# Last layers of a four-layer chain on one core: norms on VectorE, routing in one go, tile buffers in the residual's home, scatters first, one word per tile read

## The chip, the cores and the metric

One core of a Trainium2 chip runs the whole program. The metric is the time of one execution on the device in microseconds. The kernel before took 426.09 us (median of three runs, 423.87 to 426.32).

## The reference

The input is x, 16 sequences of 128 tokens and 128 features, in float32. Four layers follow each other. Layer 0 is an adapter with a norm, layer 1 is attention of 16 heads and a feed-forward of 512, layer 2 is a feed-forward whose weights belong to the sequence's own expert. Layer 3, which the change is mostly about, is this:

```python
mu = x.mean(-1, keepdims=True)
var = x.var(-1, keepdims=True)
h = (x - mu) * jax.lax.rsqrt(var + 1e-05) * ln_g + ln_b
m_t = h.mean(1, keepdims=True)
v_t = h.var(1, keepdims=True)
h_norm = (h - m_t) * jax.lax.rsqrt(v_t + 1e-08)
...
h = h_norm * gamma[:, None, :] + beta[:, None, :]
h_flat = h.reshape(-1, D)
probs = jax.nn.softmax(h_flat @ router_w, axis=-1)
gates, idx = jax.lax.top_k(probs, TOPK)
gates = gates / gates.sum(-1, keepdims=True)
...
hid = jax.nn.relu(jnp.einsum('nd,edf->nef', h_flat, exp_w1) + exp_b1)
eout = jnp.einsum('nef,efd->ned', hid, exp_w2) + exp_b2
y = jnp.einsum('ned,ne->nd', eout, combine)
return x + y.reshape(x.shape)
```

There are 8 experts and each token goes to its best two; `combine` holds the two gates.

## The kernel before

The sequences are worked on in four groups of four (n = 0 to 3), 512 tokens each. Each engine has its own list of calls, written out by hand, and semaphores join them; there is no planner. What an engine does next is therefore fixed by its list, and a call that waits holds up everything behind it on that engine.

After attention the feed-forward of layer 1 runs group by group (`ff_hidden`, `ff_out`, the residual `residual3`), then layer 2 (`turn_x3`, `l2_hidden`, `l2_out`, with `spread4` and `norm4` on VectorE). Layer 3 of a group is a chain through several engines:

- VectorE: `spread_l3` gathers mean and variance of each token. `shift_l3` makes the shift. The square root's inverse is either one power on GpSimd (`power`, for the norms listed in POWERS) or eleven small VectorE instructions (`rsqrt`, lines 1157 to 1167).
- ScalarE: `norm_l3` applies scale and shift, four activations.
- TensorE: `turn_x4` transposes so that tokens lie along the free axis. ScalarE: `x4_turned` reads that from PSUM and applies gain and offset.
- VectorE: `spread_token` and `shift_token`, the norm over tokens; ScalarE: `token_norm` applies it.
- TensorE: `router` makes the logits, `turn_back` transposes back; ScalarE: `rows_turned` copies the rows to `hrow` with their home row beside them.
- VectorE: `pick` finds the two experts, TensorE: `ranks` counts tokens before each one, VectorE: `find_places` makes the row of each token, `weigh_gates` the gates. GpSimd: `scatter` writes the rows to `x_rows` in HBM by indirect DMA, 8 per group.

Groups 0 and 1 are batch 0, groups 2 and 3 are batch 1. After two groups, `list_counts` and `list_tiles` (VectorE, one partition) make a table of NT = 23 tiles of 128 rows, each of one expert, so there are 46 tiles. Per tile:

- SP (`load_tile`, lines 386 to 400): reads the expert's number from the table, loads `exp_pack` of that expert (first weight and both biases, 322 KB), reads the row's number, loads 128 rows of `x_rows` (64.5 KB). The buffers are NW = 8 deep; before tile t it waits for the output of tile t - 8.
- TensorE: `turn_tile`, `tile_hidden`, `tile_out`; ScalarE: `tile_turned`, `tile_relu`; VectorE: `tile_target`, `tile_out` (adds the second bias, writes one of NY = 4 buffers); GpSimd sends the tile's rows to `y_home` in HBM.

TensorE turns tile t + 2 and makes the hidden layer of tile t + 1 before it makes the output of tile t. The pieces of layer 3 for groups 2 and 3 are put between the tiles of batch 0 on each engine by `if t == ...` lines. SP waits for scatters 0 and 1 before the rows of tile 0, and for scatters 2 and 3 before those of tile 23. Results come back by `load_results(g)`, `combine` adds the two gated rows per token to the residual, and `store(g)` writes the group. `store(0)` and `store(1)` stand in SP's list ahead of and behind the last tile's load.

## Time and profile before

| what | us |
|---|---|
| median of three runs | 426.09 |
| the profiled execution's own time | 428.58 |
| its span in the trace | 426.3 |
| TensorE matmuls busy | 334.2 (78%) |
| VectorE busy | 227.1 (53%) |
| ScalarE busy | 205.6 (48%) |
| GpSimd busy | 192.4 (45%) |

All times in the trace count from the start of the span. TensorE is the busiest engine, but that is an average over stages: attention ends near 190 us, layers 1 and 2 fill the time to 266 us, the tiles run from 280 to 412 us, and the rest is the way back of the results. Which wait ends last has to be read for each stage from the timelines. Idle time of an engine that others don't wait for costs nothing.

### The profile page before, as it was taken

The page shows a single profiled execution, that of the slowest core. Times are in us where ns is not written, and L with a number is a line of the kernel's source. Part 1 is how long each engine was busy: PE and PEld are TensorE (multiplying, and loading weights), DVE is VectorE, ACT ScalarE, POOL GpSimd, SP SyncE. Part 2 cuts the span into 40 slices and gives each one's busy share as a digit, 9 for nine tenths or more (in the row PEclk, how much of TensorE's full clock was granted, in tenths as well). Part 3 has the DMA queues.
Part 4 walks back from the last instruction along what each step waited for, and adds up shares of the span by engine and source line. Part 5 has one row for each costly group of instructions (what it writes and reads, how often), then busy time and mean ns, then how long its engine had stood idle before and what let it go on. Part 6 is the DMA issues. An engine that isn't in the chain of part 4 may idle for free.

```text
span 426.3 us, 9524 instructions
## 1 busy us (share of the span) xinstructions
PE 334.2 (78%) x2838; PEld 268.2 (63%) x2838; DVE 227.1 (53%) x1343; ACT 205.6 (48%) x558; POOL 192.4 (45%) x209
## 2 busy tenths in 40 slices
PE   3998766999899898978958999077889528959840
PEld 3475533666666575737944999077889528859840
DVE  5479946878979889413173528953334201111504
ACT  1322682554545454562846674147755405645620
POOL 7032350878888884104020467104447754332530
PEclk9999998999999999999996989569999959998995
DMA  7999910253434780430039112466567236787715
GB/s 237 393 416 413 412 49 1 100 198 120 181 116 184 301 254 17 135 139 1 2 109 358 75 40 83 109 184 168 138 175 201 89 93 198 196 236 196 212 44 148
DMA packets 34365, 71.62 MB, mean 168 GB/s; under 512 B 4235, under 2 KB 20747, under 8 KB 32012
## 3 DMA queue, kind: packets, MB, share of 16 engines
q1 hardware_dynamic: 31820, 65.89, 47.3%
q0 software_dynamic: 2496, 5.13, 3.5%
q8 instruction: 24, 0.39, 0.4%
q14 instruction: 25, 0.20, 0.2%
HBM read 55.59 MB, written 15.42 MB: 167 GB/s over the span
## 4 chain that ended last, share of the span: by engine, by line
DVE 34%; PE 32%; issue 10%; SPq 8%; DMA 5%; ACT 5%; POOL 3%; DVEq 0%; POOLq 0%; ACTq 0%
PE ps L441 29%; DVE biasx L1312 9%; DVE bias L1312 3%; DMA k_late<-x_rows 3%; SPq L391 2%; DVE st L1360 2%; SPq L390 2%; SPq L392 2%; SPq L400 1%; ACT v_late L1124 1%; ACT late L873 1%; POOL x_rows L1711 1%; POOL y_home L1732 1%; DMA late<-y_home 1%; DVE y_rows L1388 1%
## 5 line engine op out<-in xcount | busy, mean ns | idle before, releaser
L1732 POOL DMA_INDIRECT y_home<-k_late,target x46 | 45.0, 979 | 78.3 <-DVE target L1576 57.9
L1124 ACT ACTIVATE v_late<-ps,k_late 128x128 f32<-128x128 f32 x184 | 52.7, 373 | 23.9 <-PE ps L441 23.3
L1580 DVE TENSOR_TENSOR k_late<-ps,k_late 128x128 f32<-128x128 f32 x46 | 13.4, 291 | 82.6 <-PE ps L441 82.4
L441 PE MATMUL ps<-w_area,v_late 128*128 x368 | 51.8, 286 | 5.7 <-ACT v_late L1124 5.7
L441 PE MATMUL ps<-q_late,k_late 128*128 128x128 f32 x368 | 52.6, 290 | 4.6 <-ACT q_late L1117 4.6
L1661 POOL TENSOR_TENSOR biasx<-biasx,mneg 128x512 f32<-128x512 f32 x40 | 45.2, 1164 | 20.1 <-ACT mneg L893 19.9
L987 ACT ACTIVATE p_area<-ps 128x512 f32<-128x512 f32 x64 | 38.2, 598 | 28.3 <-PE ps L441 27.3
L441 PEld LDWEIGHTS ps<-q_late,k_late 128*128 128x128 f32 x368 | 48.5, 205 | 4.8 <-ACT q_late L1117 4.8
L441 PEld LDWEIGHTS ps<-w_area,v_late 128*128 128x128 f32 x368 | 47.1, 200 | 7.0 <-issue 6.9
L1312 DVE CUSTOM_DVE_ANT_0 biasx<-ps,biasx 128x128 f32<-128x128 f32 x192 | 42.2, 285 | 14.7 <-PE ps L441 14.2
L820 PE MATMUL ps<-packed,k_late 128*128 128x128 f32 x46 | 14.2, 309 | 29.7 <-DMA k_late<-x_rows 29.7
L1682 POOL TENSOR_TENSOR rs<-rs,minus_half 128x4 f32<-128x4 f32 x12 | 12.2, 1020 | 49.9 <-DVE rs L1365 49.5
L574 PE MATMUL ps<-packed,biasx 128*128 128x128 f32 x192 | 29.6, 277 | 0.4 <-ACT mT L993 0.4
L1117 ACT ACTIVATE q_late<-ps 128x128 f32<-128x128 f32 x46 | 13.1, 288 | 29.9 <-PE ps L820 27.0
L820 PEld LDWEIGHTS ps<-packed,k_late 128*128 128x128 f32 x46 | 7.1, 154 | 32.1 <-issue 18.5
L441 PE MATMUL ps<-k_masked,q_cols 32*128 32x512 f32 x128 | 19.0, 664 | 7.4 <-DVE mp L1330 7.4
L441 PE MATMUL ps<-mT,msel 128*128 128x128 bf16 x256 | 24.7, 219 | 0.0
L441 PE MATMUL ps<-p_area,vaug 128*32 128x128 f32 x512 | 24.1, 282 | 0.4 <-ACT p_area L987 0.3
L1651 POOL TENSOR_TENSOR rs<-rs,minus_half 128x4 f32<-128x4 f32 x8 | 8.5, 1063 | 34.9 <-DVE rs L1236 34.9
L441 PE MATMUL ps<-late,weights 128*128 128x512 f32 x32 | 17.9, 695 | 7.9 <-ACT k_late L1022 7.5
L574 PEld LDWEIGHTS ps<-packed,biasx 128*128 128x128 f32 x192 | 21.8, 141 | 3.5 <-issue 2.6
L1033 ACT ACTIVATE v_late<-ps,bi 128x128 f32<-128x128 f32 x64 | 18.2, 381 | 6.4 <-PE ps L441 6.1
(230 smaller groups left out, 703.0 us busy)
## 6 DMA issues: line engine op xcount, KB each, us to landing
k_late<-in_exp_pack SPq DMA_DIRECT2D x46, 322.0 KB, 3.0
biasx<-in_attn_bias SPq DMA_DIRECT2D x12, 1024.0 KB, 5.0
x_rows<-tail SPq DMA_DIRECT2D x12, 752.5 KB, 20.4
bias<-in_attn_bias SPq DMA_DIRECT2D x4, 1024.0 KB, 11.4
b_late<-in_l_w SPq DMA_DIRECT2D x8, 512.0 KB, 4.5
biasx<-in_l_w SPq DMA_DIRECT2D x8, 512.0 KB, 6.4
k_late<-x_rows SPq DMA_DIRECT2D x46, 64.5 KB, 2.6
w_area<-in_exp_w SPq DMA_DIRECT2D x1, 2048.0 KB, 10.1
```

Of the source, the lines that this page charges most:

```text
L441: return pe.matmul(o, l, r, start=start, stop=stop, **kw)
L574: pe.matmul(bank4(2 + q % 2)[:, i, :], bias[t % NB][:, q * HQ + i, :], ident[:, :], start=(i == 0), stop=False, is_transpose=True, skip_gr ...
L820: pe.transpose(bank4(3 + t % 2)[:, 0, :], xt[t % NW][:, 0:D], ident[:, :]).then_inc(t_turned, 1)
L987: act.activation(pT[q % 2], bank4(2 + q % 2), ACT.Exp).then_inc(exp_ready, 1)
L1033: ins = act.activation(h2T[j][:, c, :], bank4((0, 1, 4, 5)[j])[:, c, :], ACT.Gelu, bias=bi2[:, c, n * GB + j:n * GB + j + 1])
L1117: act.activation(xtT[t % 2], bank4(3 + t % 2)[:, 0, :], ACT.Copy).then_inc(t_xT, 1)
L1124: ins = act.activation(hid[t % 2][:, c, :], bank4(t % 2)[:, c, :], ACT.Relu, bias=packs[t % NW][:, FF + c:FF + c + 1])
L1312: ins = v.tensor_tensor_reduce(here, bank4(SCORE_BANK[i])[:, s, :], here, 1.0, -3.0e38, ALU.add, ALU.max, mx[:, t % 2, h:h + 1])
L1580: v.tensor_tensor(y_out[t % NY], bank4((2, 5)[t % 2])[:, 0, :], packs[t % NW][:, FF + FC:PACK], ALU.add).then_inc(t_y, 1)
L1661: ins = pool.tensor_tensor(part, part, mneg[t % GB][:, :].unsqueeze(1).to_broadcast([S, HQ, S]), ALU.add)
L1682: pool.tensor_tensor(rs[:, 3, c:c + GB], rs[:, 0, c:c + GB], minus_half[:, :], ALU.pow).then_inc(power_ready, 1)
L1732: pool.indirect_dma_start(y_home, bass.IndirectOffsetOnAxis(ap=target[:, t:t + 1], axis=0), y_out[t % NY], None).then_inc(y_sent[t // NT][ ...
```

## The change

The change touches the last layers only. In words:

- `norm_l3` and `token_norm` go from ScalarE to VectorE for all groups (as tensor_scalar with the scale and the mean, so that `shift_l3` falls away); `x4_turned` and `rows_turned` go to VectorE for groups 2 and 3 and stay on ScalarE for groups 0 and 1.
- POWERS takes in ("n", 3) and ("l", 3), so these two use GpSimd's power.
- TensorE's list: the router of group 0 comes before `turn_x4(1)`, `ff_out(3)` is split around `ranks(0)`, `ranks(1)` comes four calls earlier, `turn_x4(2)` stands ahead of the tiles, and the pieces of groups 2 and 3 stand at tiles 1 to 8 instead of 2 to 14. The other engines' lists follow.
- The rows' buffers `xt` and four of the `y_out` lie in `x_in` (the residual's home), eight `y_out` in `v_late`; NY is 12. The table lies in `y_late`.
- GpSimd starts `scatter(0)` ahead of `layer_bias(3)`, and scatters groups 2 and 3 at tiles 4 to 7, four DMAs each, instead of at tiles 10 to 17, two each.
- SP reads one word per tile, `code = row * 8 + expert`, and takes it apart with a mask and a shift. The first eight packs are issued before the wait for scatters 0 and 1, and four packs before the wait for scatters 2 and 3; for these tiles the word is read twice.
- The results of batch 0 are loaded after tile NT + 17 instead of NT + 12 and combined from tile NT + 17 instead of NT + 15; a combine waits for its own half only.

```diff
-POWERS = (("x", 0), ("x", 1), ("x", 2), ("x", 3), ("n", 0), ("l", 0), ("n", 1), ("l", 1), ("t", 0), ("t", 1),
-          ("t", 2), ("t", 3))
+POWERS = (("x", 0), ("x", 1), ("x", 2), ("x", 3), ("n", 0), ("l", 0), ("n", 1), ("t", 0), ("l", 1), ("t", 1),
+          ("n", 3), ("t", 2), ("l", 3), ("t", 3))
-NY = 4
+AHEAD = 4
+NY = 12
...
+        def tile_code(t):
+            return sp.value_load(code_i[:, t:t + 1], min_val=0, max_val=E3 * CAP * E3 + E3 - 1)
+        def load_pack(t, code):
+            if t >= NW:
+                sp.wait_ge(t_y, t - NW + 1)
+            sp.dma_start(packs[t % NW], dram["exp_pack"][code & (E3 - 1)]).then_inc(pack_loaded[t % NW], 16)
+        def load_rows(t, code):
+            if t >= NW:
+                sp.wait_ge(t_y, t - NW + 1)
+            sp.dma_start(xt[t % NW], x_rows[bass.ds(code >> 3, 128), :]).then_inc(xt_loaded[t % NW], 16)
...
+        for t in range(NW):
+            load_pack(t, tile_code(t))
+        for n in range(2):
+            sp.wait_ge(scattered[n], 16 * 2 * GB)
+        for t in range(NW):
+            load_rows(t, tile_code(t))
+        for t in range(NW, NTILES):
             if t == NT:
                 sp.wait_ge(table_ready, 2)
-            load_tile(t)
-            if t == NT + 12:
+                for u in range(NT, NT + AHEAD):
+                    load_pack(u, tile_code(u))
+                for n in range(2, NG):
+                    sp.wait_ge(scattered[n], 16 * 2 * GB)
+            if NT <= t < NT + AHEAD:
+                load_rows(t, tile_code(t))
+            else:
+                load_tile(t)
+            if t == NT + 17:
                 load_results(0)
                 load_results(1)
...
 (TensorE)
         ff_out(2)
+        router(0)
+        turn_back(0, (r3_sum, 1))
         turn_x4(1, (e_hl, 1))
-        router(0)
-        turn_back(0, (e_hl, 2))
-        ff_out(3)
-        turn_x3(2, (e_row, 1))
+        ff_out(3, first)
         ranks(0)
+        ff_out(3, second)
+        turn_x3(2, (e_hl, 2))
         router(1)
-        turn_back(1, (x3T_ready, 3))
+        turn_back(1, (e_row, 1))
         l2_hidden(2, 0)
-        turn_x3(3, (e_row, 2))
+        turn_x3(3, (x3T_ready, 3))
         l2_hidden(2, 1)
+        ranks(1)
         l2_hidden(2, 2)
         l2_out(2, 0)
         l2_hidden(2, 3)
-        ranks(1)
...
+        turn_x4(2, (r3_sum, 4))
         turn_tile(0)
         turn_tile(1)
         tile_hidden(0)
         for t in range(NTILES):
-            if t == 2:
-                turn_x4(2, (r3_sum, 4))
+            if t == 1:
+                router(2)
+                turn_back(2, (e_hl, 3))
+            if t == 3:
+                turn_x4(3, (e_row, 3))
             if t == 4:
-                turn_x4(3, (e_hl, 3))
+                ranks(2)
             if t == 6:
-                router(2)
-                turn_back(2, (e_hl, 4))
...
+                router(3)
+                turn_back(3, (e_hl, 4))
+            if t == 8:
                 ranks(3)
...
 (VectorE)
+        def norm_l3(n):
             m, r = scales("l", n)
+            for j in range(GB):
+                ins = v.tensor_scalar(xs3[n % 2][:, j, :], row(x4, n, j), m[:, j:j + 1], r[:, j:j + 1],
+                                      ALU.subtract, ALU.mult)
+            ins.then_inc(e_xs, 1)
+        def x4_turned(n):
+            v.wait_ge(e_psum, n + 1)
+            v.tensor_scalar(hl[n % 2], bank4(7), col(C_LNG), col(C_LNB), ALU.mult, ALU.add).then_inc(e_hl, 1)
...
+            for j in range(GB):
+                ins = v.tensor_scalar(hfs[n % 2][:, j, :], hl[n % 2][:, j, :], r[:, j:j + 1],
+                                      rs[:, 2, c + j:c + j + 1], ALU.mult, ALU.add)
+            ins.then_inc(e_hfs, 1)
+        def rows_turned(n):
+            v.wait_ge(e_back, n + 1)
+            v.wait_ge(scattered[n - 2], 16 * 2 * GB)
+            v.tensor_copy(hrow[n % 2][:, :, :, D], homes.rearrange("p (k b) -> p k b", k=2)[:, :, n * GB:(n + 1) * GB])
+            for k in range(2):
+                ins = v.tensor_copy(hrow[n % 2][:, k, :, 0:D], bank4(7))
+            ins.then_inc(e_row, 1)
...
+            step(v.tensor_scalar(row_f2, row_f, float(E3 * CAP), float(E3), ALU.min, ALU.mult))
+            v.tensor_tensor(code_i[:, sl], row_f2, expert_f, ALU.add).then_inc(table_ready, 1)
...
         norm4(0)
         spread_l3(0)
         spread4(1)
-        shift_l3(0)
+        norm_l3(0)
         norm4(1)
+        spread_token(0)
         spread_l3(1)
-        shift_l3(1)
-        spread_token(0)
-        shift_token(0)
+        token_norm(0)
+        norm_l3(1)
         residual3(2)
+        pick(0)
         spread_token(1)
-        pick(0)
-        shift_token(1)
-        residual3(3)
         weigh_gates(0)
         find_places(0)
+        token_norm(1)
+        residual3(3)
         pick(1)
...
         spread4(2)
         norm4(2)
         spread_l3(2)
+        norm_l3(2)
         spread4(3)
-        shift_l3(2)
+        x4_turned(2)
+        spread_token(2)
         norm4(3)
+        token_norm(2)
         spread_l3(3)
-        shift_l3(3)
...
         for t in range(NTILES):
             tile_target(t)
             tile_out(t)
-            if t in (NT + 15, NT + 16, NT + 17, NT + 18):
-                combine((t - NT - 15) // 2, (t - NT - 15) % 2)
+            if t in (NT + 17, NT + 18, NT + 19, NT + 20):
+                combine((t - NT - 17) // 2, (t - NT - 17) % 2)
+            if t == 0:
+                norm_l3(3)
+            if t == 1:
+                pick(2)
             if t == 2:
-                spread_token(2)
+                rows_turned(2)
             if t == 3:
-                shift_token(2)
+                x4_turned(3)
+                spread_token(3)
             if t == 4:
-                spread_token(3)
...
+                weigh_gates(2)
+                find_places(2)
+                token_norm(3)
             if t == 6:
-                pick(2)
+                pick(3)
+            if t == 7:
+                rows_turned(3)
             if t == 8:
-                weigh_gates(2)
+                find_places(3)
             if t == 9:
-                find_places(2)
...
+                list_counts(1)
+            if t == 10:
                 list_tiles(1)
...
 (GpSimd)
         power("t", 1)
+        scatter(0, (0, 1))
         layer_bias(3)
-        scatter(0, range(GB))
+        scatter(0, (2, 3))
         scatter(1, range(GB))
+        power("n", 3)
+        power("t", 2)
+        power("l", 3)
...
-            if 10 <= t < 14:
-                scatter(2, (t - 10,))
-            if 14 <= t < 18:
-                scatter(3, (t - 14,))
+            if t in (4, 5):
+                scatter(2, (2 * t - 8, 2 * t - 7))
+            if t in (6, 7):
+                scatter(3, (2 * t - 12, 2 * t - 11))
```

ScalarE's list loses the calls that went to VectorE; of group 2 and 3 it keeps `gate_tanh`, at tiles 3 and 8 instead of 8 and 13. The `(TensorE)`, `(VectorE)` and `(GpSimd)` lines only name the engine of the lines below them.

## Rows read from the trace of the kernel before

**Rows 1.** The page's chain that ended last: shares of the span by engine.
```profile
DVE 34%; PE 32%; issue 10%; SPq 8%; DMA 5%; ACT 5%; POOL 3%; DVEq 0%; POOLq 0%; ACTq 0%
```
**Rows 2.** Timeline, TensorE then ScalarE, 217 to 238: start, us, instructions, [idle before <-releaser].
```profile
217.62 1.88 PE L441 MATMUL ps<-late,weights 128*128 128x512 f32 x4
225.13 6.32 PE L441 MATMUL ps<-late,weights 128*128 128x512 f32 x8 [5.63 <-ACT k_late L1022]
...
233.44 3.73 PE L441 MATMUL ps<-weights,k_late 128*128 128x128 f32 x32
...
221.43 1.65 ACT L873 ACTIVATE late<-xn,rs 128x128 f32<-128x128 f32 x4 [5.15 <-DVE rs L1436]
223.09 1.28 ACT L1022 ACT_TABLE_LOAD   x1
```
**Rows 3.** Timeline of TensorE: the last matmuls of layer 2.
```profile
263.02 2.84 PE L441 MATMUL ps<-biasx,v_late 128*128 128x128 f32 x24
```
**Rows 4.** Timeline of VectorE: tensor_scalars by four, then the preamble of the tiles.
```profile
140.03 1.95 DVE L1388 TENSOR_SCALAR y_rows<-x_in,mv,rs 128x128 f32<-128x128 f32 x4
...
168.12 1.11 DVE L1388 TENSOR_SCALAR y_rows<-x_in,mv,rs 128x128 f32<-128x128 f32 x4
...
255.98 0.19 DVE L1478 TENSOR_TENSOR rank<-ps,first_slot 128x32 f32<-128x32 f32 x1 [6.82 <-PE ps L441]
...
261.68 0.69 DVE L1413 TENSOR_TENSOR q_late<-ps,q_late 128x512 f32<-128x512 f32 x1
...
264.06 0.17 DVE L1162 TENSOR_SCALAR rs<-rs 128x4 int32<-128x4 int32 x1
...
266.25 1.14 DVE L1421 SCALAR_TENSOR_TENSOR q_late<-q_late,mv,tail 128x128 f32<-128x128 f32 x4
...
282.93 0.15 DVE L1576 TENSOR_TENSOR target<-k_late,route 128x1 int32<-128x1 f32 x1
```
**Rows 5.** GpSimd's scatters: first and last of batch 0; line 1711's ns min/median/max, starts.
```profile
246.98 1.18 POOL L1711 DMA_INDIRECT x_rows<-y_late,place_i  x1 [2.00 <-issue]
...
266.89 1.07 POOL L1711 DMA_INDIRECT x_rows<-biasx,place_i  x1 [0.30 <-issue]
...
L1711 POOL DMA_INDIRECT x_rows<-biasx,place_i x16: 956/962/1242, 257.8 to 344.3; - x16
```
**Rows 6.** Waits from 282 to 349: who waited for whom, total, times, longest.
```profile
PE ps L820 <- DMA k_late<-x_rows: 12.1, 1, 12.1
...
PE ps L441 <- ACT v_late L1124: 5.3, 5, 1.4
```
**Rows 7.** Stretches: length; busy PE, PEld, DVE, ACT, POOL; clock; DMA share; GB/s.
```profile
298.71:299.99 1.28, 1.28 (x14) 1.28 (x13) 0.86 (x5) 0.00 (x0) 0.58 (x2) 1.00 0.69 254
307.33:309.04 1.71, 1.71 (x19) 1.71 (x18) 0.50 (x4) 1.27 (x5) 0.93 (x2) 1.00 0.70 118
348.80:411.00 62.20, 52.41 (x411) 50.27 (x412) 13.07 (x64) 32.80 (x119) 22.99 (x24) 0.94 0.68 192
```
**Rows 8.** Chain of waits, one tile of batch 1 on SP's queue: start, us, line.
```profile
353.53 0.33 SPq L400
...
354.63 0.33 SPq L391
...
355.72 0.33 SPq L400
```
**Rows 9.** Timeline of TensorE: transposes of two tiles that nothing holds up.
```profile
356.66 0.27 PE L820 MATMUL ps<-packed,k_late 128*128 128x128 f32 x1
...
358.55 0.27 PE L820 MATMUL ps<-packed,k_late 128*128 128x128 f32 x1
```
**Rows 10.** The end: chain of waits (two), timeline of VectorE (the last tile's output).
```profile
399.82 0.40 SPq L414
...
402.16 3.92 DMA k_late<-x_rows
...
411.66 0.29 DVE L1580 TENSOR_TENSOR k_late<-ps,k_late 128x128 f32<-128x128 f32 x1 [1.22 <-PE ps L441]
```

More of the change, by code:

```diff
@@ L314, in build @@
         sem(n) for n in ("t_turned", "t_xT", "t_hidden", "t_relu", "t_out", "t_target", "t_y"))
-    y_sent = [[sem(f"y_sent{batch}_{i}") for i in range(NY)] for batch in range(NBATCH)]
-    y_loaded = [sem(f"y_loaded{g}") for g in range(NG)]
+    y_sent = [sem(f"y_sent{i}") for i in range(NY)]
+    y_loaded = [[sem(f"y_loaded{g}_{k}") for k in range(2)] for g in range(NG)]
     combined = sem("combined")
@@ L407, in load_results @@
             for i in range(NY):
-                sp.wait_ge(y_sent[batch][i], 16 * len([t for t in range(NT) if (batch * NT + t) % NY == i]))
+                sp.wait_ge(y_sent[i], 16 * len([t for t in range((batch + 1) * NT) if t % NY == i]))
             for k in range(2):
-                sp.dma_start(y_back[g][:, k, :, :], y_rows_dram[k, :, g * GB:(g + 1) * GB, :]).then_inc(y_loaded[g], 16)
+                sp.dma_start(y_back[g][:, k, :, :], y_rows_dram[k, :, g * GB:(g + 1) * GB, :]
+                             ).then_inc(y_loaded[g][k], 16)
         def store(g):
@@ L671, in ff_hidden, with ff_out @@
                 mm(ps[:, 4 + c % 2, :], w_1[:, c * 128:(c + 1) * 128], flat(hf[n % 2])).then_inc(w1_psum, 1)
-        def ff_out(n):
-            pe.wait_ge(ff_ready, FC * (n + 1))
-            if n:
-                pe.wait_ge(x3_ready, n)
-            if n == 2:
-                pe.wait_ge(r3_sum, 2)
-            for j in range(GB):
+        def ff_out(n, sequences=range(GB)):
+            if sequences[0] == 0:
+                pe.wait_ge(ff_ready, FC * (n + 1))
+                after_start(pe, x3_ready, n)
+                if n == 2:
+                    pe.wait_ge(r3_sum, 2)
+            for j in sequences:
                 for c in range(FC):
@@ L1092, in _ @@
         l2_hidden(1, 3)
-        norm_l3(0)
         ff_hidden(2)
@@ L1096, in _ @@
         x4_turned(0)
-        norm_l3(1)
         ff_hidden(3, second)
-        token_norm(0)
+        rows_turned(0)
         x4_turned(1)
-        rows_turned(0)
         gate_tanh(0)
         x3_turned(2)
-        token_norm(1)
         rows_turned(1)
@@ L1133, in _ @@
         for t in range(NTILES):
-            if t == 1:
-                norm_l3(3)
-            if t == 2:
-                x4_turned(2)
-            if t == 4:
-                x4_turned(3)
-            if t == 5:
-                token_norm(2)
-            if t == 6:
-                rows_turned(2)
-            if t == 8:
-                gate_tanh(2)
-            if t == 9:
-                token_norm(3)
-            if t == 11:
-                rows_turned(3)
-            if t == 13:
+            if t == 3:
+                gate_tanh(2)
+            if t == 8:
                 gate_tanh(3)
@@ L1441, in spread_token, with token_norm @@
             spread("t", n, lambda j: hl[n % 2][:, j, :], 1e-8)
-        def shift_token(n):
+        def token_norm(n):
             m, r = scales("t", n)
@@ L1571, in tile_target @@
             if t >= NY:
-                before = t - NY
-                batch = before // NT
-                v.wait_ge(y_sent[batch][t % NY],
-                          16 * len([u for u in range(batch * NT, before + 1) if u % NY == t % NY]))
+                v.wait_ge(y_sent[t % NY], 16 * (t // NY))
             v.tensor_tensor(target[:, t:t + 1], xt[t % NW][:, D:D + 1], slots[:, t:t + 1], ALU.max).then_inc(t_target, 1)
```

102 lines of the change are left out of this document (30 added, 72 removed).

## The prediction

> **What bounds the kernel now.** I read the page's chain of waits first: it is spread over VectorE, TensorE, bare issue and SP's queue, so no engine's busy time is the bound and each stage has its own last wait [rows 1]. The timeline of the engines by stretches then gives these waits.
>
> Around 220 us TensorE stands idle for 5.6 us and then runs four 512-column chunks in 6.3 us, where a chunk at full pace takes 0.94 (two in 1.88). What ended the idle is ScalarE, which had itself waited 5.15 us for VectorE's shift of layer 3's norm, done the norm, and only then loaded its table and begun the GELUs [rows 2]. TensorE's last matmul of layer 2 ends at 265.9 [rows 3]. VectorE reads the counts of `ranks(1)` at 256.0, is through with the tile list at 261.7, and needs 21.25 us for the norms of groups 2 and 3 before tile 0 can be written out [rows 4]. GpSimd's 16 scatters of batch 0 run from 247.0 to 268.0, one per 1.27 us [rows 5]. In the tiles, TensorE waits 5.3 us for ScalarE's relus, which stand behind norm work, and 12.1 us once, at the batch boundary, for the first rows of batch 1, since scatters 2 and 3 end only at 345 [rows 5, 6]. In batch 1 SP needs 2.19 us per tile [rows 8] where TensorE, not held up, needs 1.89 [rows 9]. The end is a store that waits for a combine, then the last tile's load, then the last 14.6 us after the last tile's output at 411.7 [rows 10].
>
> **The change part by part.**
>
> **1. Norms leave ScalarE.** `norm_l3(0)` no longer stands ahead of the GELUs, so the 1.28 us table load runs at 216.3 and the GELUs follow the matmuls. Chunks 2 to 5 take 4 x 0.9 from 219.5, the turn 0.5, two chunks 1.8: `ff_out(2)` starts at 225.4 instead of 233.4 [rows 2], **8.0 us earlier**. On VectorE, four 128x128 tensor_scalars cost 1.1 us alone and 1.95 where a GpSimd operation ran [rows 4]; I take 1.1, since most groups meet an idle GpSimd, and keep 1.95 for the range. They replace a 0.16 us shift each.
>
> **2. Routing of groups 0 and 1.** Followed operation by operation with these durations: `token_norm(0)` ends 229.7, `pick(0)` 233.5, `ranks(0)` 235.4, places of group 0 236.6, `token_norm(1)` 238.4, `pick(1)` 241.5, `ranks(1)` 244.0 (it now stands after two l2_hiddens instead of four and an l2_out). VectorE reads it at 244.1, 11.9 us earlier than in [rows 4], and spends the same 5.7 us plus two small list instructions (0.4). Layer 2's remaining matmuls, at 0.89 per sequence, end at **256.5, 9.4 earlier** than in [rows 3]. Scatters start at 237.5, with one `layer_bias` of 1.3 among them, and end at 259.1; the last lands 261.5. The later weight loads of layer 2 are issued by the same x4 semaphore as before and aren't waited for.
>
> **3. VectorE's preamble.** It starts when `l2_out(2,3)` is done, 251.3 (261.7 before). Its 21.25 us lose two root chains of 2.19 us [rows 4], now one GpSimd power each beside other work, and two shifts (0.4); they gain `norm_l3(2)` 1.1, `x4_turned(2)` 0.7 (priced as the 128x512 PSUM read at 261.68), a token spread 1.5 and `token_norm(2)` 1.7. Net 21.5, plus 0.3 of waiting: VectorE is at tile 0 at **273.1 instead of 282.9**. The loads are no bound: SP issues eight packs from 249 to 258 ahead of its wait for the scatters and the first rows at 261.6, landed by 264; TensorE can't use them before 264.9, as `turn_x4(2)` waits for the sum of group 3. The word per tile is read twice for these eight, 0.5 us each, hidden there.
>
> **4. Tiles 0 to 11.** Eleven further tiles at 1.9 are 20.9 us. TensorE also does one turn (0.45), two `ranks` (1.71 each) and one `router` with its turn back (1.28) [rows 7]: 5.15. Two waits are new: `turn_x4(3)` at tile 3 stands on the row copies that VectorE makes after tile 2's output (2.5), and `router(3)` at tile 6 on `token_norm(3)` (1.4). The 5.3 us behind ScalarE go. Tile 11 is out at 273.1 + 30.0 = **303.1**.
>
> **5. Batch boundary.** GpSimd pays the same 16 scatters, now at tiles 4 to 7: 286 + 20 x 1.27 = 311.3, landed 313.7. It is then seven tiles behind and catches up 0.6 per tile; twelve output buffers cover it (tile 20 needs tile 8's send at 315.6, TensorE is there at 320). The table is ready at 305. At tile 23 SP issues four packs; the fourth waits for tile 18's output (316.6), so the rows of tile 23 land at 320.5, when TensorE wants them (320.4). The 12.1 us **go**, and tile 22 is out at 324.
>
> **6. SP's pace.** A tile's two halves take 1.10 and 1.09 us, of which all but about 0.57 is the register load of a word [rows 8]; one load falls: 2.19 - 0.52 + 0.1 for the mask and the shift = 1.8, below TensorE's 1.89 [rows 9]. So TensorE sets the pace; tile 41 is out at 303.1 + 30 x 1.9 = **360.1**.
>
> **7. The end.** `store(0)` still stands ahead of tile 45's load in SP's queue and waits for `combine(0,1)`, which moves from tile 39 to tile 41: 361.6. From that store to the landing it took 399.8 to 406.1, 6.3 us [rows 10]; less one word, 5.7. So TensorE is held at 362.0 until 367.3: this **new wait costs 5.3 us**. Then 5.6 us to the last output, as from 406.1 to 411.7, and 14.6 to the end [rows 10], less 0.6 for combining a half as soon as it lands. The span: 361.6 + 5.7 + 5.6 + 14.6 - 0.6 = **386.9 us**, against 426.3.
>
> The profiled execution took 428.6, 2.3 around its span, and stood 2.5 above the median of 426.1. So 386.9 + 2.3 - 2.5 = **387 us**.
>
> Edits costed at nothing: the table's move, the banks, and the gate copies (they lie beside VectorE's slack, 13 us busy of 62 in batch 1 [rows 7]). Without that slack the list instructions would cost their 0.4.
>
> **The rivals.**
>
> *Contention of VectorE and GpSimd.* Four tensor_scalars took 1.95 us beside a GpSimd operation and 1.11 alone [rows 4]. Eight such groups move to VectorE. If each meets a GpSimd instruction and each lies on the path, 8 x 0.85 = 7 us, and with the row copies 9: 396. Against it: five of the eight meet a GpSimd that waits in my schedule. The Trainium skill (SBUF — State Buffer, section Who interferes with whom) states that a tensor_scalar or copy in a two-port mode and a GpSimd instruction exclude each other for a whole instruction, which speaks against this change. By that rule, the trace agrees in direction: the longer group lay beside a GpSimd tensor operation; that descriptor writing is held in the same way is shown by no row here. Chance 0.14.
>
> *The transfers become the bound.* Batch 1 moved 192 GB/s at a DMA share of 0.68 over 62.2 us for 25 tiles [rows 7], some 280 GB/s at a full share. At 1.9 us a tile of 450 KB wants 240, a share near 0.85, before the results' loads. Seven tiles of prefetch speak against a stall. If 34 tiles ran at 2.15: +8.5, 396. Chance 0.12.
>
> *The boundary wait stays.* Packs ahead of rows at tile 23, the places of group 3 at tile 8 ahead of GpSimd's scatters, and the list at tile 10 all have to be in time. If one isn't, the wait comes back with up to its 12.1: 399. Chance 0.08. That the change doesn't do what it says is this case.
>
> *Slower: GpSimd's queue.* From 286 on it has 16 scatters and 42 sends in one queue. At 1.27 us each it is done with TensorE; it decides from 126 / 58 = 2.2 us each, where the end would be as late as now. The longest issue in the trace took 1.24 instead of 0.96 [rows 5]. At 2.5 each: 286 + 145 + 14.6 = 446, some 448 with what lies around. Chance 0.03.
>
> **How the numbers follow.** Forecast 387 with 0.63; the three middle cases have 0.34, the slower one 0.03. The unknowns of the forecast itself: the tensor_scalars (+3 if half are held), the new wait at the end (0 to 5.3, so -5 where the store isn't late), waits among the interleaved pieces (+4). The range 380 to 400 takes these and the middle rivals. Measurement tells about 1% (4 us) from no change. Faster by over 1%: 0.95; within 1%: 0.02, left for two rivals together with a slow GpSimd; slower: 0.03.
>
> **What would show it.** Step 1: no idle of TensorE ahead of the GELUs near 220. Step 2: `ranks(1)` near 244. Step 3: the first tile's output near 273. Step 4: waits at tiles 3 and 6 of 1 to 3 us. Step 5: no wait for rows at tile 23. Step 6: outputs 1.9 us apart, SP waiting for outputs instead of issuing. Step 7: a gap of about 5 us before tile 45's rows. The forecast is wrong if tiles come more than 2 us apart, or if VectorE is what TensorE's tiles wait for.

## The result and the profile after

The changed kernel took **394.57 us** (median of four runs, 393.13 to 395.80), the kernel before, timed with it, 424.98 (421.50 to 426.32). The ratio is 0.930, with a 95% interval of 0.923 to 0.937: faster by 30 us. The forecast was 387 with a range of 380 to 400, so the time lay in the range, 7.6 us above the forecast. The profiled execution took 395.80, its span is 393.8. Medians below are taken over all executions of a kernel, ratios without those that lie over 1.5% above its quickest.

Busy times and the chain that ended last, from the page of the changed kernel:

```profile
PE 328.2 (83%) x2838; PEld 266.8 (68%) x2838; DVE 236.7 (60%) x1361; ACT 189.2 (48%) x518; POOL 193.9 (49%) x211
...
PE 45%; DVE 36%; DMA 6%; issue 4%; ACT 4%; SPq 2%; POOL 1%; DVEq 0%; POOLq 0%; ACTq 0%
```

TensorE's share of the chain rises from 32% to 45%; "issue" falls from 10% to 4% and SP's queue from 8% to 2% [rows 1]. TensorE is now the last to be waited for in most of the tiles.

**A mark that both kernels share.** The last chunk of layer 1's hidden product (24 matmuls, 2.84 us) lies ahead of everything that the change touches. Timeline of TensorE, the kernel before:

```profile
214.94 2.84 PE L441 MATMUL ps<-biasx,v_late 128*128 128x128 f32 x24
```

The changed kernel, from the mark to the second half of the GELUs; then ScalarE:

```profile
212.22 2.84 PE L460 MATMUL ps<-biasx,v_late 128*128 128x128 f32 x24
214.90 5.75 PE L460 MATMUL ps<-late,weights 128*128 128x512 f32 x12
220.49 0.60 PE L737 MATMUL ps<-packed,late 128*128 128x128 f32 x4
...
213.58 1.28 ACT L1044 ACT_TABLE_LOAD   x1
```

TensorE reached the mark at 214.94 in one kernel and at 212.22 in the other, though the code up to there is the same. So 2.7 us of the difference of the two spans are no effect of the change. Other executions reached it at 207.5 or 211, and the times follow; the last section shows where this arises. From here on times are told as distances from this mark. Behind it the kernel before took 211.4 us (426.3 less 214.94) and the changed one 181.6: **the change gave 29.8 us** in this pair, and 35.4 by the changed kernel's second execution in the table below. The twelve matmuls of the row at 214.90 and the GELUs now run without the 5.63 us of idle time of [rows 2].

The changed kernel was also profiled a second time, with the experiments (last column). The forecast column is the prediction's times less 214.94. Each number is the start of the row named, or the end for matmuls, less the start of the mark:

| from the mark, us | before | forecast | after | after, again |
|---|---|---|---|---|
| `ff_out(2)` starts | 18.5 | 10.5 | 10.4 | 10.4 |
| VectorE reads `ranks(1)` | 41.0 | 29.2 | 31.3 | 28.9 |
| layer 2's last matmul ends | 50.9 | 41.6 | 45.3 | 41.5 |
| VectorE at tile 0 | 68.0 | 58.2 | 61.4 | 57.4 |
| tile 11 out | 102.9 | 88.2 | 94.2 | 88.9 |
| tile 22 out | 140.0 | 109.1 | 115.7 | 111.0 |
| tile 41 out | 187.3 | 145.2 | 154.5 | 148.0 |
| last tile out | 196.7 | 158.0 | 167.5 | 161.8 |
| end of the span | 211.4 | 172.0 | 181.6 | 176.0 |

In the first execution 4 us are lost between 20 and 45, and never regained. Distances from the mark also differ by up to 2 us between executions in code that they share: tile 11 was out at 88.9, 89.0 and 90.8 in three kernels of the experiments whose code is the same up to there, after VectorE had come to tile 0 at 57.4 or 57.5. So a difference of under 2 us between two single executions proves nothing by itself.

Three timelines of the first execution show where the 4 us went: VectorE, GpSimd, TensorE.

```profile
228.63 1.03 DVE L1461 TENSOR_TENSOR gate<-top 128x4 f32<-128x4 f32 x1
...
238.15 0.17 DVE L1461 TENSOR_TENSOR gate<-top 128x4 f32<-128x4 f32 x1
...
239.40 1.92 DVE L1468 TENSOR_TENSOR chosen<-oh 128x32 f32<-128x32 f32 x1
...
228.38 1.27 POOL L1703 TENSOR_TENSOR q_late<-k_late,tail 128x512 f32<-128x512 f32 x1 [2.18 <-DVE k_late L1392]
...
239.01 0.96 POOL L1712 DMA_INDIRECT x_rows<-y_late,place_i  x1 [0.30 <-issue]
239.99 1.27 POOL L1703 TENSOR_TENSOR q_late<-k_late,biasx 128x512 f32<-128x512 f32 x1
...
232.87 3.59 PE L460 MATMUL ps<-weights,k_late 128*128 128x128 f32 x16
...
241.38 0.41 PE L762 MATMUL ps<-chosen,route 128*128 128x32 f32 x2 [0.97 <-DVE chosen L1468]
...
243.38 2.06 PE L460 MATMUL ps<-k_late,b_late 128*128 128x128 f32 x8
```

Read downwards: sixteen matmuls take 3.59 us where nine of eleven executions with this routing need 2.03 (the granted clock was 0.59 from 232 to 236, most of it at the lower level of 1.2 GHz, against 1.00 from 230 to 232). This makes the router of group 1, and VectorE's `chosen` behind it, some 1 us late, so that `chosen` comes to lie beside GpSimd's `layer_bias(3)`. It takes 1.92 us instead of 0.19 and ends 0.06 behind that operation, TensorE waits 0.97 for it, and behind the wait eight matmuls take 2.06 us instead of 1.06 (clock 0.58 from 243 to 247). The same in small stands in the first line: `gate` takes 1.03 us beside `layer_bias(2)` and 0.17 the next time.

The later waits of TensorE in the changed kernel; first between the tiles of batch 0, then for the rows of a tile:

```profile
264.73 1.09 PE L737 MATMUL ps<-packed,late 128*128 128x128 f32 x4 [7.17 <-DVE q_late L1397]
...
272.36 1.06 PE L460 MATMUL ps<-weights,late 128*128 128x8 f32 x8 [1.03 <-DVE late L1440]
281.22 0.63 PE L737 MATMUL ps<-packed,late 128*128 128x128 f32 x4 [1.89 <-DVE y_late L1449]
290.41 1.06 PE L460 MATMUL ps<-weights,late 128*128 128x8 f32 x8 [1.13 <-DVE late L1440]
...
323.70 0.30 PE L843 MATMUL ps<-packed,x_in 128*128 128x128 f32 x1 [1.04 <-DMA x_in<-x_rows]
...
360.56 0.33 PE L843 MATMUL ps<-packed,x_in 128*128 128x128 f32 x1 [2.31 <-DMA x_in<-x_rows]
...
372.60 0.43 PE L843 MATMUL ps<-packed,x_in 128*128 128x128 f32 x1 [3.99 <-DMA x_in<-x_rows]
372.83 1.92 PE L460 MATMUL ps<-q_late,k_late 128*128 128x128 f32 x8
```

The wait of 12.1 us at the batch boundary [rows 6] is down to 1.04. The 3.99 is the new wait that the forecast put at 5.3. What stands in SP's queue ahead of the last two waits shows why they are there:

```profile
347.04 0.33 SPq L395 DMA_DIRECT2D k_late<-in_exp_pack  x1
...
348.78 0.33 SPq L395 DMA_DIRECT2D k_late<-in_exp_pack  x1
349.33 0.33 SPq L400 DMA_DIRECT2D x_in<-x_rows  x1
350.09 2.27 SPq L415 DMA_DIRECT2D late<-y_home  x4
353.21 0.36 SPq L395 DMA_DIRECT2D k_late<-in_exp_pack  x1
353.80 0.36 SPq L400 DMA_DIRECT2D x_in<-x_rows  x1
...
359.97 0.33 SPq L400 DMA_DIRECT2D x_in<-x_rows  x1
368.12 0.40 SPq L420 DMA_DIRECT2D out<-xn  x1
369.34 0.36 SPq L395 DMA_DIRECT2D k_late<-in_exp_pack  x1
369.92 0.33 SPq L400 DMA_DIRECT2D x_in<-x_rows  x1
```

`load_results` puts four transfers between the loads of tiles 40 and 41: the packs at 348.78 and 353.21 are 4.43 us apart instead of 1.74. The rows of tile 41, issued at 353.80, were usable only at 360.56, 6.8 us later, where the median from issue to landing of all tiles' rows is 2.9. In the second execution TensorE waited only 0.64 at this place:

```profile
349.38 0.33 PE L843 MATMUL ps<-packed,x_in 128*128 128x128 f32 x1 [0.64 <-DMA x_in<-x_rows]
```

`store(0)` waits from 360.3 to 368.1 for `combine(0,1)`, and the load of the last tile stands behind it. Three stretches of the changed kernel (columns as in [rows 7]):

```profile
273.00:305.00 32.00, 28.71 (x240) 28.17 (x240) 18.74 (x113) 14.51 (x54) 18.51 (x20) 0.95 0.55 148
305.00:328.00 23.00, 21.96 (x196) 21.72 (x195) 5.29 (x31) 15.23 (x59) 17.51 (x19) 1.00 0.82 239
328.00:380.00 52.00, 44.99 (x381) 44.06 (x379) 12.81 (x63) 29.11 (x110) 25.11 (x26) 0.97 0.69 202
```

TensorE is busy for 21.96 of 23 us around the boundary; the DMA engines, at 0.82, aren't full.

### The profile page after: what moved, and what is told of

Read it like the earlier page. It is cut to its first block, busy times and chain, and to the rows that moved or that the text cites. A ratio compares the mean times of both kernels' runs of the same rounds, so it can differ in the third digit from the quotient of the medians.

```text
span 393.8 us, 9456 instructions
## 1 busy us (share of the span) xinstructions
PE 328.2 (83%) x2838; PEld 266.8 (68%) x2838; DVE 236.7 (60%) x1361; ACT 189.2 (48%) x518; POOL 193.9 (49%) x211
## 4 chain that ended last, share of the span: by engine, by line
PE 45%; DVE 36%; DMA 6%; issue 4%; ACT 4%; SPq 2%; POOL 1%; DVEq 0%; POOLq 0%; ACTq 0%
PE ps L460 40%; DVE biasx L1296 9%; DVE bias L1296 3%; DMA x_in<-x_rows 3%; DVE st L1344 3%; ACT yT L895 1%; DVE mv L1347 1%; PE ps L593 1%; DVE q_late L1405 1%; DVE xn L1409 1%; DVE y_rows L1372 1%; PE ps L843 1%; DVE ctxn L1329 1%; DMA late<-y_home 1%; DVE rden L1327 1%
## 5 line engine op out<-in xcount | busy, mean ns | idle before, releaser
L460 PE MATMUL ps<-w_area,v_late 128*128 x368 | 50.3, 281 | 0.4 <-ACT v_late L1124 0.4
L1737 POOL DMA_INDIRECT y_home<-v_late,target x32 | 31.5, 984 | 32.8 <-DVE v_late L1582 17.0
L1683 POOL TENSOR_TENSOR rs<-rs,minus_half 128x4 f32<-128x4 f32 x14 | 14.4, 1026 | 61.3 <-DVE rs L1349 60.9
L1582 DVE TENSOR_TENSOR v_late<-ps,k_late 128x128 f32<-128x128 f32 x32 | 9.3, 291 | 49.6 <-PE ps L460 49.6
L1652 POOL TENSOR_TENSOR rs<-rs,minus_half 128x4 f32<-128x4 f32 x8 | 8.5, 1062 | 31.9 <-DVE rs L1220 31.9
L460 PE MATMUL ps<-k_masked,q_cols 32*128 32x512 f32 x128 | 18.2, 640 | 7.1 <-DVE mp L1314 7.1
L1296 DVE DVE_READ_ACCUMULATOR2_ANT mx<- 128x1 f32 x256 | 21.1, 82 | 0.0
L460 PEld LDWEIGHTS ps<-mT,msel 128*128 128x128 bf16 x256 | 19.9, 99 | 0.8
L843 PE MATMUL ps<-packed,x_in 128*128 128x128 f32 x46 | 13.2, 292 | 7.3 <-DMA x_in<-x_rows 7.3
```

Of the source, the lines that this page charges most:

```text
L460: return pe.matmul(o, l, r, start=start, stop=stop, **kw)
L843: pe.transpose(bank4(3 + t % 2)[:, 0, :], xt[t % NW][:, 0:D], ident[:, :]).then_inc(t_turned, 1)
L1296: ins = v.tensor_tensor_reduce(here, bank4(SCORE_BANK[i])[:, s, :], here, 1.0, -3.0e38, ALU.add, ALU.max, mx[:, t % 2, h:h + 1])
L1683: pool.tensor_tensor(rs[:, 3, c:c + GB], rs[:, 0, c:c + GB], minus_half[:, :], ALU.pow).then_inc(power_ready, 1)
L1737: pool.indirect_dma_start(y_home, bass.IndirectOffsetOnAxis(ap=target[:, t:t + 1], axis=0), y_out[t % NY], None).then_inc(y_sent[t % NY], 16)
```

## The experiments

Five statements were to be tested: the norm's way off ScalarE gives 8 us, one word per tile gives the pace, early scatters remove the boundary wait, twelve buffers cover GpSimd's lag, and the last wait comes from the order of SP's queue. Then, whether `chosen` is held by GpSimd. The rival to each is that its term is hidden by another.

**x1_norm_act: the norm of layer 3's group 0 back on ScalarE, ahead of the GELUs.**

```diff
 (ScalarE)
         l2_hidden(1, 3)
+        norm_l3(0)
         ff_hidden(2)
...
 (VectorE)
-        norm_l3(0)
+        shift_l3(0)
...
```

> The changed kernel with one step undone: the norm of layer 3 for group 0 runs on ScalarE again, ahead of the GELUs of the feed-forward. Theory (step 1 of the prediction): TensorE stands idle about 5 us near 218 again and ff_out(2) starts 6 to 8 us later; what follows on TensorE and VectorE moves with it, so the time rises by 5 to 8 us, to about 401. Rival: VectorE's own chain for group 0 would have held the routing anyway; then ff_out(2) is late but the tiles start as before, and the time rises by 0 to 2 us.

Measured: 403.75 us median (398.54 to 408.94), from the mark 188.8. TensorE's timeline has the old picture back, and `ff_out(2)` starts 18.5 behind the mark instead of 10.4:

```profile
225.13 6.34 PE L461 MATMUL ps<-late,weights 128*128 128x512 f32 x8 [5.64 <-ACT k_late L1045]
```

`chosen` was held here too (1.81 us), so the fair pair is the first execution of the changed kernel: layer 2 ends 8.0 us later and the span 7.2. The times alone, spread over 10 us, wouldn't show this. The first theory holds.

**x2_two_words: two words read for each tile that isn't loaded ahead.**

```diff
         def load_tile(t):
-            code = tile_code(t)
-            load_pack(t, code)
-            load_rows(t, code)
+            load_pack(t, sp.value_load(expert_i[:, t:t + 1], min_val=0, max_val=E3 - 1))
+            load_rows(t, tile_code(t))
```

> The changed kernel with SP reading two words per tile again (the expert's number and the code), for the tiles that are not loaded ahead. Theory (step 6): SP then needs about 2.2 us per tile against TensorE's 1.9 and sets the pace of batch 1: +5 to 8 us, about 401. Rival: seven tiles of prefetch and the waits elsewhere cover it: 0 to 2 us.

Measured: 403.19 us median (399.64 to 405.07), from the mark 186.9, 10.9 more than the changed kernel without the hold (176.0). By the medians it is 8.6 above the first ones of the changed kernel (394.57) and 10.3 above the later ones (392.86). Of the 10.9, 2.9 are lost by tile 22 and 8.7 between tiles 22 and 41. SP's queue, packs 2.30 us apart, and the row of waits from 255 to 390, which has 7.3 us in three waits in the changed kernel:

```profile
339.92 0.33 SPq L395 DMA_DIRECT2D k_late<-in_exp_pack  x1
...
342.22 0.33 SPq L395 DMA_DIRECT2D k_late<-in_exp_pack  x1
...
PE ps L842 <- DMA x_in<-x_rows: 13.8, 9, 4.4
```

The theory holds, and its price was set too low.

**y4_before_one_word: the kernel before with this one part of the change.**

```diff
-            e = sp.value_load(expert_i[:, t:t + 1], min_val=0, max_val=E3 - 1)
-            r = sp.value_load(row_i[:, t:t + 1], min_val=0, max_val=E3 * CAP)
+            code = sp.value_load(code_i[:, t:t + 1], min_val=0, max_val=E3 * CAP * E3 + E3 - 1)
...
```

> The kernel before with one word per tile (expert and row folded into one value, as the changed kernel has it) and nothing else changed. Theory (step 6 alone): SyncE's pitch of 2.19 us per tile in the later batch falls to about 1.75, TensorE's 1.89 becomes the pace, and with 21 tiles at 0.3 us the whole is about 5 to 7 us faster than the kernel before. Rival: the tile loads are bound by the transfers or by TensorE there anyway, 0 to 2 us.

Measured: 415.88 us median (414.36 to 417.65), ratio to the kernel before 0.983 (0.977 to 0.988); from the mark 201.2 against 211.4. From tile 22 to tile 41 it needs 37.3 us where the kernel before needs 47.3 (140.0 to 187.3 in the table). Before and behind that stretch the two differ by about 1 us either way. By the medians of the same call (423.25 and 415.88) the gain is 7.4. So **one word is worth 7 to 10 us**, a quarter to a third of the whole. The expectation counted undisturbed tiles at 2.19 us; the mean of the kernel before over these 19 tiles is 47.3 / 19 = 2.49. A queue that is itself the bound never makes up for what comes between, and four loads of results did come between. That they make up the whole difference is argued, not shown.

**x3_scatter_late: the scatters of groups 2 and 3 at tiles 10 to 17 again.**

```diff
-            if t in (4, 5):
-                scatter(2, (2 * t - 8, 2 * t - 7))
-            if t in (6, 7):
-                scatter(3, (2 * t - 12, 2 * t - 11))
+            if 10 <= t < 14:
+                scatter(2, (t - 10,))
+            if 14 <= t < 18:
+                scatter(3, (t - 14,))
```

> The changed kernel with the scatters of groups 2 and 3 at tiles 10 to 17, two DMAs each, as before. Theory (step 5): GpSimd ends them some 15 us later, near 333, and TensorE waits 10 to 13 us for the rows of tile 23: about 406. Rival: the wait at the boundary went because the table and the places came earlier, and the scatters' place matters little: 0 to 3 us.

Measured: 405.73 us median (400.82 to 410.42), from the mark 192.5, 16.5 more than 176.0. The last scatter of GpSimd, and TensorE at tile 23:

```profile
325.65 0.96 POOL L1712 DMA_INDIRECT x_rows<-biasx,place_i  x1 [0.30 <-issue]
...
330.75 0.45 PE L843 MATMUL ps<-packed,x_in 128*128 128x128 f32 x1 [16.41 <-DMA x_in<-x_rows]
```

The theory holds, and the loss is larger than the 10 to 13 us expected. The wait is longer than the old 12.1 since TensorE is through with its other work 106.9 behind the mark, where the kernel before was at 121.7, while the last scatter comes only 11 us earlier; an earlier TensorE only waits longer until the scatters move with it.

**x4_ny4 and w3_ny4_again: four output buffers instead of twelve.**

```diff
-NY = 12
+NY = 4
```

> The changed kernel with 4 output buffers per tile loop instead of 12. Theory: GpSimd is up to seven tiles behind after the early scatters, so tiles 8 to 12 wait for a free buffer and TensorE is held about 10 us: about 404. Rival: TensorE would catch up because the rows of batch 1 hold it anyway, or GpSimd's lag is short: 0 to 3 us.

The first run looked like a miss: 393.79 us median (392.64 to 395.64), 0.8 below the changed kernel's. But its profiled execution reached the mark at 207.3, not at 212.2, and had no hold of `chosen`; from the mark it needed 183.4. So it was run once more, beside the changed kernel.

> Four output buffers instead of twelve, in the same call as the changed kernel. Theory (the buffers carry the sends behind GpSimd's scatters of the later batch): by the last chunk of layer 1 as the mark, tile 22 is out 120 us behind it against 112 to 113, the end 183 against 177.5; the time 4 to 6 us above the changed kernel's. Rival (the first run of this edit, whose median lay 0.8 us below): no difference, within 1.5 us.

Measured: 398.32 us (397.82 to 400.19, six runs), against 392.86 for the changed kernel in the same call; from the mark 184.5 against 176.0, tile 22 out at 121.7 against 111.0. VectorE's timeline has waits for sends that the changed kernel hasn't, and one of them reaches TensorE:

```profile
307.70 0.16 DVE L1578 TENSOR_TENSOR target<-x_in,route 128x1 int32<-128x1 f32 x1 [3.73 <-DMA y_home<-v_late,target]
...
312.38 0.16 DVE L1578 TENSOR_TENSOR target<-x_in,route 128x1 int32<-128x1 f32 x1 [4.32 <-DMA y_home<-v_late,target]
...
308.31 2.07 PE L460 MATMUL ps<-w_area,v_late 128*128 x8 [3.86 <-DVE v_late L1582]
```

Sixteen scatters and the sends share one queue, so the sends fall behind, and the buffers carry them. They are worth 5.5 us by the medians of this call, and 8.5 and 7.4 by the two traces; the medians mix executions that reached the mark at different times, the traces don't.

**y1_store_last: store(0) behind the load of the last tile.**

```diff
-            if t == NTILES - 2:
-                store(0)
             if t == NTILES - 1:
+                store(0)
                 store(1)
```

> store(0) goes out behind the load of the last tile instead of ahead of the last two, so SyncE's wait for combine(0,1) stands behind every pack and row load. Theory (the one wait that step 7 of the prediction forecast): the wait of TensorE of 3.99 us before tile 45's rows and the slow matmuls behind it (3 groups of eight some 0.8 us longer each) go, the end comes about 5 us earlier, 389 to 390 us. Rival: the two stores then meet the last two tiles' work and the end is set by the stores or the last combine, 0 to 2 us earlier.

Measured: 384.54 us median (380.47 to 388.31), ratio to the kernel before 0.910 (0.903 to 0.918); from the mark 170.8, **5.2 less** than 176.0. At tile 41 this execution was 1.5 us behind the other, in code that the edit leaves alone; from tile 41 to the last output it needs 7.2 us where the changed kernel needs 13.9, so the store's move is worth some 6.7 there. SP's queue and TensorE: the loads run through, the two stores follow when they can, and no wait is left ahead of tile 45.

```profile
353.19 0.33 SPq L400 DMA_DIRECT2D x_in<-x_rows  x1
358.46 4.18 SPq L420 DMA_DIRECT2D out<-xn  x2
...
356.89 0.27 PE L842 MATMUL ps<-packed,x_in 128*128 128x128 f32 x1
358.79 0.27 PE L842 MATMUL ps<-packed,x_in 128*128 128x128 f32 x1
```

**y2_results_last: results of groups 0 and 1 loaded, combined and stored behind the last tile.**

```diff
-            if t == NT + 17:
-                load_results(0)
-                load_results(1)
...
+        load_results(0)
+        load_results(1)
         load_results(2)
         load_results(3)
...
```

> Results of groups 0 and 1 are loaded, combined and stored behind the last tile instead of among tiles 41 to 45. Theory: both waits of TensorE in the last six tiles (2.31 us before tile 41, 3.99 before tile 45) and the slow matmuls go, about 7 to 8 us, but the tail behind the last tile has twice the combines (16 more VectorE instructions, some 2.4 us of busy time by the rows of the combine) and twice the stores; net 3 to 6 us faster than the changed kernel, 389 to 392 us. Rival: the tail of 14.05 us grows by as much as the waits give back, 0 to 2 us either way.

Measured: 385.60 us median (379.00 to 388.21), ratio 0.914 (0.908 to 0.920); from the mark 169.5. Tile 41 is out at 146.9 (148.0 in the changed kernel), tiles 22 to 41 take 36.0 us, which is TensorE's own pace. The tail from the last tile's output grows from 14.2 to 15.4. From tile 22 to the last output it needs 43.2 us where y1_store_last needs 44.7, so 1.5 are won on the way and 1.3 lost at the end: no gain over y1_store_last, whose median in the same call is 384.54. The edit takes the store and the results' loads away together, so it doesn't separate them; y1_store_last shows that the store is most of it.

**y3_bias_late: `layer_bias(3)` behind the scatters of group 0.**

```diff
-        scatter(0, (0, 1))
-        layer_bias(3)
-        scatter(0, (2, 3))
+        scatter(0, range(GB))
+        layer_bias(3)
```

> GpSimd's layer_bias(3) moves behind the eight scatters of group 0, so it no longer stands beside VectorE's `chosen` of group 3. Theory (a VectorE operation with two inputs in SBUF stands still while a GpSimd tensor operation runs): `chosen` takes 0.2 us instead of 1.92, TensorE's wait of 0.97 before ranks(1) and the slow matmuls behind it shrink, layer 2 ends 1.5 to 3 us earlier and so does the whole. Rival: `chosen` was long for another reason and stays at 1.9, no change of the time (within 1 us).

Measured: 392.23 us median (386.11 to 393.93), from the mark 177.1, `chosen` 0.19 us. **This settles nothing**: x2_two_words, x3_scatter_late, x4_ny4, y1_store_last and y2_results_last, with `layer_bias(3)` where the change puts it, also showed 0.19. The hold is an accident of timing, and the question became how often it strikes.

**w2_after_again: the changed kernel, unaltered.**

> The changed kernel once more, unaltered. In its first profiled execution layer 2 ended 42.5 us behind the last chunk of layer 1's hidden product (2.84 us, three times eight matmuls), with a stretch at the lower granted clock and `chosen` held for 1.92 us; five other executions with the same code there needed 38.6. Theory (an accident of that execution): 38.6 here, `chosen` 0.2 us, and tile 0's output 57.5 us behind the mark instead of 61.5, the end some 177.5 behind it instead of 181.6. Rival (a property of this kernel, which the small edits of the others removed): 42.5 and 1.92 again.

Measured: 392.86 us median of six; the times fall into two groups, 385.56 (two) and 392.69 to 394.61 (four), and the profiled execution is one of the first. That the hold doesn't strike in every execution of the changed kernel is shown:

```profile
207.46 2.84 PE L460 MATMUL ps<-biasx,v_late 128*128 128x128 f32 x24
...
228.03 2.03 PE L460 MATMUL ps<-weights,k_late 128*128 128x128 f32 x16
...
233.62 0.19 DVE L1468 TENSOR_TENSOR chosen<-oh 128x32 f32<-128x32 f32 x1
...
235.14 1.27 POOL L1703 TENSOR_TENSOR q_late<-k_late,biasx 128x512 f32<-128x512 f32 x1
```

The sixteen matmuls take 2.03 us, `chosen` is over 1.3 us before `layer_bias(3)` begins, and layer 2 ends 41.5 behind the mark. Which of the other five times had the hold isn't known; they have no trace. Of eleven profiled executions with the changed routing, two (the first, and x1_norm_act) had the slow matmuls and the hold together, nine neither.

**w1_best: store(0) moved, and the root of layer 3's group 2 on GpSimd's power.**

```diff
+          ("l", 2),  (POWERS, ahead of ("n", 3))
...
-            if t == NTILES - 2:
+            if t == NTILES - 1:
                 store(0)
-            if t == NTILES - 1:
                 store(1)
...
 (GpSimd)
         scatter(1, range(GB))
+        power("l", 2)
```

> store(0) behind the last tile's load, and the root of layer 3's group 2 taken on GpSimd's power behind the scatters of group 1 instead of VectorE's eleven instructions. Expected: VectorE's preamble 1.1 us shorter than in the kernel with the store alone moved, 383 to 386 us median, the best of all. Rival: GpSimd's power comes late or its result waits behind the scatters, and the time is that of the kernel with the store alone moved or above.

Measured: 381.99 us median of six (379.42 to 386.91), ratio to the kernel before 0.901 (0.895 to 0.908), 10.9 us below the changed kernel's median in the same call. The quickest of each, 379.42 and 385.56, are the ones with a trace and differ by 6.1; from the mark it is 169.7 against 176.0, **6.3 us less**. The rest of the 10.9 isn't shown to be the edit's: four of the changed kernel's six times lie near 393. VectorE is at tile 0 at 56.3 instead of 57.4, 1.1 less, as expected, but this brings nothing. TensorE waits for the first rows instead, 1.38 where the changed kernel waits 0.39:

```profile
257.52 0.48 PE L842 MATMUL ps<-packed,x_in 128*128 128x128 f32 x1 [1.38 <-DMA x_in<-x_rows]
```

Tile 1 is out at 60.0 in both, tile 11 at 89.0 and 88.9. From tile 41 to the last output it needs 7.1 us against 13.9: all of the gain is the store's.

**The parts don't add up to the whole.** Undone one at a time, the norm costs 7.2 us, the word 10.9, the scatters 16.5 and the buffers 7.4 to 8.5, over 40 together, where the change gave 29.8 to 35.4. The parts lean on each other: the buffers are needed only because the scatters come early, and the scatters weigh more the earlier TensorE comes. The other reorderings of TensorE's and VectorE's lists were not tested by themselves.

## Why the prediction was right or wrong

*Step 1, norms off ScalarE, 8.0 us.* Right: `ff_out(2)` starts 8.1 earlier from the mark, and x1_norm_act takes it back.

*Step 2, routing, layer 2's end 9.4 us earlier.* Right in the second execution (41.5 against 41.6 forecast), 3.8 late in the first. What failed there is a term that the step hadn't: a VectorE operation of 0.2 us that stands beside a GpSimd tensor operation. The rival on contention looked at tensor_scalars only. Those were not held: in groups of four they took 1.11 to 1.12 us, at 289.24 beside a scatter at 289.82 and at 225.56 beside a power on 128x4. But none of them met a GpSimd operation on 128x512. In the kernel before, one did: of the 1.95 us of the group at 140.03 [rows 4], one tensor_scalar took 1.18 and the others 0.34 each, with a GpSimd operation of 1.22 us from 140.16. So the prices of the rival stand, and the change escaped it because the operations didn't meet. The two that were held, `gate` and `chosen`, have both inputs in SBUF. The Trainium skill (SBUF — State Buffer, section Who interferes with whom) states that such an instruction contends with a GpSimd instruction that reads SBUF; the trace agrees for `gate`, which ends at 229.66 with `layer_bias(2)` at 229.65, and for the end of `chosen`. What held `chosen` from 239.40 to 239.99, while the record shows an indirect DMA on GpSimd (to 239.97), is open: in the second execution `chosen` lay beside such a DMA (232.89 to 233.85) from start to end, and took 0.19. That the slow matmuls start the chain is read from the order of the rows; no run provoked them.

*Step 3, the preamble.* Right within 0.7: from layer 2's end to tile 0 16.0 us in both executions, forecast 16.6.

*Step 4, tiles 0 to 11 in 30.0 us.* Mis-sized: 32.8 and 31.5. The two waits named came as 1.89 and 1.13 (forecast 2.5 and 1.4), but `router(2)` waits 1.03 for `token_norm(2)`, which wasn't in the sum. The further 1.3 of the first execution isn't taken apart; in the other kernels with twelve buffers the stretch takes 31.3 to 33.6 us.

*Step 5, the boundary.* The 12.1 us go, as forecast, all but 1.04 (1.66 in the second execution), since the rows of tile 23 land later than counted. The twelve buffers do cover GpSimd's lag; without them 7.4 and 8.5 us are lost.

*Step 6, SP's pace.* Right on the pace: packs at 347.04 and 348.78 are 1.74 apart where 1.8 was forecast, and tiles 1.90. What failed is the term of 30 x 1.9, which has no stop in it. Four loads of results in SP's queue at 350.1 hold up the issue of tile 41 by 2.7 us, and its rows also take 6.8 us to come instead of 2.9; together this made TensorE wait 2.31 at tile 41, and 0.64 in the second execution, which the forecast had not. With it tiles 22 to 41 came 2.04 us apart on average, over the 2 that the forecast had named as a sign of being wrong, and 1.95 in the second execution. SP gains only 0.16 us per tile on TensorE, so a pause of 2.7 is regained in some 17 tiles. With the loads behind the tiles no wait is left there (y2_results_last); which of the two counts for more, the pause or the slow transfer, no run separates.

*Step 7, the end.* The mechanism is right. The wait was 3.99 (4.17) against 5.3, but the matmuls behind it ran slowly (1.92 us for eight, the lower clock level's pace), and moving the store gave 5.2, or 6.7 counted from tile 41. From tile 41 to the last output 13.0 and 13.9 us against 12.8; the tail was 14.1 and 14.2 against 14.0.

*The sum.* From the mark the forecast was 9.6 us too short for the first execution: 3.8 layer 2, 2.8 in tiles 0 to 11, 0.6 at the boundary, 2.7 in tiles 22 to 41, 0.3 at the end, and 0.6 the other way in the preamble. The earlier mark hid 2.7 of it, and that was luck: with the mark where the kernel before had it, the same execution would have come 9.6 above the forecast. For the second it was 4.0 too short. What the sum lacked are waits that nobody had listed: `router(2)` in step 4, the rows of tile 23 in step 5, the results' loads in step 6, and in the first execution the hold of step 2.

*The other rivals.* The transfers didn't become the bound: the DMA engines' share was 0.82 around the boundary and 0.69 behind it. GpSimd's queue went at the counted 1.27 us per operation, far from the 2.2 at which it would have decided, and the boundary wait stayed away all but its 1.04.

## What to carry to other kernels

Before costs are worked out, find a piece of work that both kernels share and count from there: here whole executions differed by 7.5 us in code that no edit touched, as much as most terms of the sum, and a median of four had hidden a loss of some 7 us in x4_ny4. Then check a gain where the edit acts: w1_best started its tiles 1.1 us earlier and had lost that by the second tile. In a queue that issues loads just faster than they are used up, put nothing that waits and no block of other transfers among them: one store moved by one place gave 5 to 7 us, one register load fewer per tile 7 to 10. And price a saved instruction on such a queue by the queue's mean pitch, disturbances included, not by its undisturbed one.

## What the runs showed of the hardware

The distance from the start to the mark is not constant. It was 214.9 (before, x1_norm_act, x2_two_words, y3_bias_late), 212.0 to 212.2 (the changed kernel, w3_ny4_again), 211.1 (y4_before_one_word) or 207.3 to 207.6 (the six others). The 7.5 us between the kernel before and the second execution of the changed one arise between 14 and 37 us, on TensorE. Its matmuls there are the same in both and begin at the same time, but run at one of two paces. The kernel before, then the changed one:

```profile
14.12 3.62 PE L441 MATMUL ps<-w1e,wsel 33*32 33x128 f32 x16
17.67 2.07 PE L441 MATMUL ps<-y_rows,w_area 33*128 33x128 f32 x8
...
14.11 2.27 PE L460 MATMUL ps<-w1e,wsel 33*32 33x128 f32 x16
16.31 1.16 PE L460 MATMUL ps<-y_rows,w_area 33*128 33x128 f32 x8
```

The first execution of the changed kernel starts quickly (1.16 us for the eight at 16.06) and is at 2.07 for the next eight at 18.47, where the second one still takes 1.16; its recorded clock from 14 to 24 us is 0.69. In the two executions of the rows above the profile gives a granted clock of 1.00 from 14 to 24 us and DMA engines that are full (a share of 1.00 and more), and no idle time of TensorE. So neither the recorded clock nor the transfers tell them apart, though the slow pace is close to half of the quick one, as between the two clock levels; what chooses between them stays open. The kernel before, whose times run from 417.69 to 427.25, spreads as widely as the changed one.

A GpSimd tensor operation on 128x512 can hold even VectorE's smallest instructions for nearly its whole length: `gate` took 1.03 us instead of 0.17 beside `layer_bias(2)` in all eleven executions with the changed routing (1.04 in one). GpSimd's powers on 128x4 didn't: in the changed kernel four instructions with both inputs in SBUF, at 268.25, took 0.35 us each beside a power from 268.42 to 269.46. A queue of GpSimd with indirect DMAs alone, 1.27 us apart, held none of VectorE's tensor_scalars.
